# Context's low part read from the PSUM bank, denominators and reciprocals kept in PSUM, ScalarE's copy of the context dropped

### What is the reference?

```python
x  = L0_attn_x                       # (2, 1024, 128), float32
xn = layernorm(x)
# 1: rotary attention, 16 heads of 8;  2: attention of 8 heads of 128, whose values and outputs are mixtures of 8 experts
gate_v, gate_o = top-2 sigmoid gates of xn, per token, head and expert
v    = sum_e gate_v[.., e] * (xn @ v_w[h, e])          # per head h
att  = softmax((xn @ q_w.T) (xn @ k_w.T).T * SCALE)
ctx  = att @ v
out2 = sum_h sum_e gate_o[.., h, e] * (ctx[h] @ o_w[h, e])
return x + attention1(xn) + out2
```

### What was edited?

`ctx_f`, `den` and `rden` leave SBUF. ScalarE makes only `ctx_hi`; VectorE subtracts it from the context in its PSUM bank, for the last head too, where GpSimd did it. The denominators and their reciprocals are written into the unused columns of the PSUM bank that holds the transposed sums, and that bank is freed after `go` instead of after the denominators. TensorE's next context product waits for `ctx_lo` instead of for `ctx_hi`.

```diff
-        pool.wait_ge(ctx_hi_made, H2)
-        pool.tensor_tensor(ctx_lo[:, :], ctx_f[:, :], ctx_hi[:, :], ALU.subtract).then_inc(ctx_split, 1)
...
             wait(act, ctx_split, s)
-            act.activation(ctx_f[:, :], pv[:, 0:QS], ACT.Copy)
             act.activation(ctx_hi[:, :], pv[:, 0:QS], ACT.Copy).then_inc(ctx_hi_made, 1)
...
                 if s:
-                    pe.wait_ge(ctx_hi_made, s)
+                    pe.wait_ge(ctx_split, s)
...
             n = D_AT["N", h]
             dve.wait_ge(d_filled, n + 1)
-            d = den[:, :].rearrange("p (t a) -> p t a", a=1)
-            dve.tensor_reduce(d, d_at(n)[:, 0:QS].rearrange("p (t k) -> p t k", k=P), AX_X, ALU.add).then_inc(d_freed, 1)
+            bank = d_at(n)
+            den = bank[:, QS:QS + NQ].rearrange("p (t a) -> p t a", a=1)
+            rden = bank[:, QS + NQ:QS + 2 * NQ].rearrange("p (t a) -> p t a", a=1)
+            then(dve.tensor_reduce(den, bank[:, 0:QS].rearrange("p (t k) -> p t k", k=P), AX_X, ALU.add))
+            then(dve.reciprocal(rden, den))
+            all_gates = gates[:, CELLS_V * E2:].rearrange("p (t c) -> p t c", t=NQ)
+            dve.tensor_tensor(go[:, :, :], all_gates[:, :, h * E2:(h + 1) * E2], rden.broadcast_to([P, NQ, E2]),
+                              ALU.mult).then_inc(d_freed, 1)
             dve.wait_ge(d_freed, n + 1)
-            then(dve.reciprocal(rden[:, :], den[:, :]))
-            all_gates = gates[:, CELLS_V * E2:].rearrange("p (t c) -> p t c", t=NQ)
-            then(dve.tensor_tensor(go[:, :, :], all_gates[:, :, h * E2:(h + 1) * E2],
-                                   rden[:, :].rearrange("p (t a) -> p t a", a=1).broadcast_to([P, NQ, E2]), ALU.mult))
...
         def split_context(s):
 
             dve.wait_ge(ctx_hi_made, s + 1)
-            dve.tensor_tensor(ctx_lo[:, :], ctx_f[:, :], ctx_hi[:, :], ALU.subtract).then_inc(ctx_split, 1)
+            dve.tensor_tensor(ctx_lo[:, :], pv[:, 0:QS], ctx_hi[:, :], ALU.subtract).then_inc(ctx_split, 1)
...
-            if 0 < s < H2:
+            if s:
                 split_context(s - 1)
```

More of the change, by code:

```diff
@@ L225, in build @@
     p_sum = sb(mid, "p_sum", [P, WIDE])
-    ctx_f = sb(mid, "ctx_f", [P, QS])
     ctx_hi, ctx_lo = sb(mid, "ctx_hi", [P, QS], F32R), sb(mid, "ctx_lo", [P, QS], F32R)
-    den, rden = sb(mid, "den", [P, NQ]), sb(mid, "rden", [P, NQ])
     go = sb(mid, "go", [P, NQ, E2])
@@ L233, in build @@
     xo_t, o_t = sb(mid, "xo_t", [P, QS]), sb(mid, "o_t", [P, QS])
-    mid_bytes = 4 * (2 * NT * P + ACT_TILES * E2 // 2 * P + 3 * BATCH * P + WIDE + 3 * QS + 2 * NQ + NQ * E2
+    mid_bytes = 4 * (2 * NT * P + ACT_TILES * E2 // 2 * P + 3 * BATCH * P + WIDE + 2 * QS + NQ * E2
                      + 2 * E2 * P + 2 * CELLS * E2 + 3 * QS)
```

### Where does the old version spend its time?

One profiled execution on the slowest core, in us unless ns is written; L12 is line 12 of the kernel. 1 busy time (PEld: TensorE's weight loads), 2 busy tenths in 40 slices (PEclk: granted clock), 3 DMA queues, 4 the chain that ended last, 5 costly groups with the idle time before them and its releaser, 6 DMA issues.

```text
span 307.6 us, 4511 instructions; the slowest of 8 cores (302.5 to 307.6 us)
## 1 busy us (share of the span) xinstructions
PE 271.6 (88%) x1508; PEld 208.8 (68%) x1508; DVE 247.0 (80%) x619; ACT 158.8 (52%) x390; POOL 172.1 (56%) x115
## 2 busy tenths in 40 slices
PE   6459299899999899999989989989989989999953
PEld 5449277565656556788778778778768868788932
DVE  4859959799976464677898898898898898888885
ACT  1024257588796967464653653643643643553500
POOL 8437804603080085079848849849849849558910
PEclk9796859799999999999999999999999999999987
DMA  6830000001000010221021021021011002001000
GB/s 125 149 85 3 0 0 0 2 1 64 6 2 0 0 70 1 67 73 68 1 70 68 0 71 69 0 70 68 0 69 70 0 0 71 1 0 70 0 0 17
DMA packets 7638, 11.03 MB, mean 36 GB/s; under 512 B 2752, under 2 KB 5440, under 8 KB 7616
## 3 DMA queue, kind: packets, MB, share of 16 engines
q1 hardware_dynamic: 7616, 10.75, 12.0%
HBM read 10.62 MB, written 0.13 MB: 35 GB/s over the span
## 4 chain that ended last, share of the span: by engine, by line
PE 66%; DVE 23%; SPq 3%; DMA 3%; ACT 3%; issue 2%; DVEq 0%
PE psum L761 12%; PE psum L763 11%; PE psum L762 11%; PE psum L864 8%; PE psum L927 6%; PE psum L912 6%; PE psum L776 5%; DVE go L1182 3%; DVE v_f L1144 3%; DMA wo_s<-in_wo_t 3%; DVE acc L1144 3%; DVE ctx_lo L1199 2%; DVE m_pad L1171 2%; ACT q_t L572 2%; PE psum L825 2%
## 5 line engine op out<-in xcount | busy, mean ns | idle before, releaser
L586 ACT ACTIVATE prod<-psum,gates 128x128 f32<-128x128 f32 x192 | 54.9, 372 | 54.4 <-PE psum L763 54.4
L1144 DVE SCALAR_TENSOR_TENSOR v_f<-psum,gates,v_f 128x128 f32<-128x128 f32 x256 | 69.5, 342 | 6.5 <-PE psum L763 6.5
L761 PE MATMUL psum<-wv_hi,x_hi 128*128 128x512 f32 x128 | 56.7, 443 | 3.1 <-DVE den L1178 2.1
L763 PE MATMUL psum<-wv_lo,x_hi 128*128 128x512 f32 x128 | 50.4, 394 | 0.0
L762 PE MATMUL psum<-wv_hi,x_lo 128*128 128x512 f32 x128 | 50.3, 393 | 0.0
L1119 DVE TENSOR_REDUCE max_pad<-psum 128x1 f32<-128x1024 f32 x32 | 38.6, 1217 | 9.8 <-PE psum L776 9.4
L622 ACT ACTIVATE prob<-psum 128x512 f32<-128x512 f32 x64 | 34.6, 597 | 15.3 <-PE psum L927 15.0
L393 POOL TENSOR_TENSOR wv_lo<-raw_v,wv_hi 128x1024 fp32r<-128x1024 f32 x8 | 19.4, 2428 | 38.9 <-ACT wv_hi L552 29.6
L1142 DVE TENSOR_SCALAR v_f<-psum,gates 128x128 f32<-128x128 f32 x64 | 19.5, 346 | 24.2 <-PE psum L763 24.0
L1144 DVE SCALAR_TENSOR_TENSOR acc<-psum,go,acc 128x128 f32<-128x128 f32 x128 | 34.5, 342 | 2.4 <-PE psum L763 2.3
L423 POOL TENSOR_TENSOR part<-prod 128x768 f32<-128x768 f32 x16 | 29.5, 1842 | 11.8 <-ACT prod L586 11.8
(11 more groups left out here) (149 smaller groups left out, 527.1 us busy)
## 6 DMA issues: line engine op xcount, KB each, us to landing
raw_v<-in_wv SPq DMA_DIRECT2D x8, 512.0 KB, 3.3
raw_o<-in_wo SPq DMA_DIRECT2D x8, 512.0 KB, 3.2
wqk_s<-in_wqk SPq DMA_DIRECT2D x1, 1024.0 KB, 12.6
x_all<-in_x SPq DMA_DIRECT2D x2, 256.0 KB, 3.3
w_in_s<-in_w_in SPq DMA_DIRECT2D x1, 256.0 KB, 6.1
b_in_s<-in_b_in SPq DMA_DIRECT2D x1, 192.0 KB, 6.2
out<-acc SPq DMA_DIRECT2D x1, 128.0 KB, 1.8
bo_s<-in_bo SPq DMA_DIRECT2D x1, 64.0 KB, 8.7
```

Of the source, the lines that this page charges most:

```text
L586: ins = act.activation(prod[:, t, e, :], bank[:, e * P:(e + 1) * P], ACT.Copy, scale=gates[:, col:col + 1])
L761: pe.matmul(bank, l_hi, r_hi, start=True, stop=False)
L763: return pe.matmul(bank, l_hi, r_lo, start=False, stop=True)
L1144: ins = dve.scalar_tensor_tensor(out=outs[side], in0=src, scalar=g, in1=outs[side], op0=ALU.mult, op1=ALU.add)
```

### How long did it take before?

| what | value |
|---|---|
| time, median of three runs | 309.03 us |
| span of the profiled execution, slowest core (its own time: the first to the last instruction) | 307.6 us |
| spans of the eight cores | 302.5 to 307.6 us |
| mean granted TensorE clock of the eight cores, share of full speed | 0.950 to 0.960 |
| busy: PE, PEld, DVE, ACT, POOL | 88%, 68%, 80%, 52%, 56% |
| chain that ended last, by engine | PE 66%, DVE 23% |
| in that chain: DVE `go`, DVE `ctx_lo` | 3%, 2% |
| VectorE's copy of 128x256 out of PSUM and its add of 128x256 with an operand in PSUM (lines 1211, 1217) | 416 ns each |
| TensorE's wait for VectorE's `acc` before the last head's outputs (298.09 us) | 1.78 us |
| GpSimd's `ctx_lo` of the last head (line 460), from 294.65 us | 0.73 us |

### What happened to the run time?

The kernel now needs 2.8% less time.

The kernel takes 300.70 us after the change (median of four runs, 300.44 to 300.87) against 309.31 us before on the same chip (four runs, 308.95 to 309.73): the ratio is 0.9721, 95% interval 0.9707 to 0.9736. It is faster by 8.6 us.

What follows compares the result with a forecast made beforehand. TensorE was taken as the bound in the second attention's steps, stalling on VectorE. 309.0 less 6.8 (waits) less 0.7 (restarts) plus 0.45 (last head's ctx_lo) gave about 302.0 us, range 300.4 to 304.6.

Steps and rivals of the forecast that it cites:

- Two SBUF operands wait for GpSimd, one in PSUM does not: At ctx_lo and go on VectorE: two SBUF operands wait for GpSimd's instruction; an operand in PSUM avoids that.
- The operands in PSUM give back 0.8 us at ctx_lo and 1.5 us at go: On VectorE, ctx_lo falls to about 0.42 us, giving back 0.8; go falls to about 0.2, giving back 1.5.
- The later release of the bank costs little: Denominators' bank: freed some 0.4 us after the denominators, which end 0.8 us earlier, so TensorE's wait mostly goes.
- Restarts after eleven waits: 0.7 us: On TensorE: no longer restarting the matmul pipeline after each of eleven stalls saves perhaps 0.7 us together.
- Little gained in the last step: Last step: little gained, since the sums of probabilities after go wait for the same GpSimd work.
- The last head's ctx_lo on VectorE costs 0.45 us at the end: Last head: ctx_lo moves from GpSimd to VectorE, behind the acc update TensorE waits for; about 0.45 us more.
- ScalarE's copy is off the path: On ScalarE: the dropped copy of the context is off the path; no term in the sum.
- The way to the other side, 316 us, if go still waited and held the bank: go still waits for GpSimd, holding the bank; five steps lose about 1.45 us each, 316 us; slower given 0.06.

### Why was the prediction right, and where its terms were off?

The main cause of the 8.6 us: before the change two short VectorE instructions with both operands in SBUF waited for GpSimd. The subtraction that makes ctx_lo, the low part of a head's context, stood behind a GpSimd add, 1.21 us instead of 0.41. So go, the output gates times the reciprocals of the denominators, came up after GpSimd's split of the next weights had begun and waited too, 1.70 us instead of 0.17. TensorE stood for the PSUM banks that VectorE freed late: 4.7 us for the one that the query maximum m_pad reads and 2.1 us for the one with the denominators. With ctx_lo's part of the change alone (its operand in PSUM, go's operands in SBUF) the kernel took 300.9 us, the whole gain; with the old operands and only GpSimd's two instructions cut to a column of each tile it took 299.6.

- *Two SBUF operands wait for GpSimd, one in PSUM does not.* Right. After the change ctx_lo and go run beside GpSimd's instructions in 0.41 and 0.17 us, and with go's part of the change alone go started 0.8 us inside the split and still took 0.17. With the reciprocals in SBUF and go moved 0.2 us behind the start of the split, go took 2.19 us and the kernel 315.3. The Trainium skill, "SBUF — State Buffer", section "Who interferes with whom", says that a VectorE instruction with two SBUF inputs contends with a GpSimd instruction that reads SBUF, and that the order of issue decides which of the two blocks. The trace agrees: with both operands in SBUF go took 2.42 us where it started with the split, and 0.18 us where it started just ahead of it.
- *The operands in PSUM give back 0.8 us at ctx_lo and 1.5 us at go.* The sizes were right, 0.80 and 1.53 us, but the 1.5 us was credited to the wrong operand; this step failed. go's operand was not needed for the gain: with only the reciprocals in SBUF, go started 0 to 0.03 us ahead of the split and took 0.17 us, because ctx_lo no longer held it up. With go's part of the change alone the kernel took 306.3 us, 3 us of the 8.6. What the operand in PSUM buys is that the order no longer matters: in the changed kernel go starts in some steps 0.01 or 0.02 us behind the split and is not held.
- *The later release of the bank costs little.* Small, but the sum had it at nothing: a weight load of TensorE still waits about 0.35 us for go in each of six steps, 2.1 us in all. With ctx_lo's part alone, where the bank is freed after the denominators as before the change, that wait is gone and the six steps took 129.1 us instead of 130.4. The two kernels' times are the same all the same, as the stretch behind the six steps was longer there (the last step 8.58 us against 8.36, from there to the store 10.11 against 9.34).
- *Restarts after eleven waits: 0.7 us.* Mis-sized. The six steps gave 8.18 us. Of this 6.7 us is idle time, and the rest, 1.45 us or 0.13 us for each wait, is that the same 657 matmuls are busy for 130.35 us instead of 131.80. That is net of what the later release cost: with ctx_lo's part alone they are busy for 129.12.
- *Little gained in the last step.* Right: it gave 0.27 us. The three sums of probabilities behind go took 4.76 us from the start of the first to the end of the last after the change and 4.46 before, again beside a GpSimd split (3.24 us after, 3.44 before).
- *The last head's ctx_lo on VectorE costs 0.45 us at the end.* The time did not show it: the stretch from the last transposes to the store became 0.15 us shorter on the slowest cores. From the last acc before the subtraction to the last acc of all, the median of the eight cores is 7.3 us against 7.5. The added subtraction is there: the first matmul behind it starts 0.39 us after that acc, not 0.15. But on the slowest cores the first six matmuls of this stretch ran at a granted clock of 0.52 before the change, and the first four ran at 1.00 after it. With ctx_lo's part alone, which has the same subtraction, the median is 8.0 us; where the last twelve matmuls stood at 0.50 throughout, the stretch took 8.14 us there and 7.86 before the change, 0.28 longer. So the missing cost was in the main a matter of the clock, and luck for the time. Why the clock fell later was not tried.
- *ScalarE's copy is off the path.* Right: with the copy put back the kernel took 300.4 us.
- *The way to the other side, 316 us, if go still waited and held the bank.* It did not happen here, but the case exists: 315.3 us with the reciprocals in SBUF and go second. That the two figures are close is luck. The working behind the 316 does not come out: the values 1.9 us later, less the 0.94 us that each wait for m_pad had taken, is about 0.96 us for each of five steps and not 1.45, about 314 us. In the run the price was a wait of 2.1 us in five steps, and the rest a granted clock of 0.50 behind some of them, which the prediction had not counted.

The terms that were off (restarts 0.7 low, last step 0.3, end 0.6) all lay on the same side, 1.6 us together. The kernel before took 309.3 us beside the changed one, not the 309.0 that the sum starts from, which takes 0.3 of it back: the time came out 1.3 us below the 302.0 forecast.

### What carries over to other kernels?

When a short VectorE instruction with two operands in SBUF has a length that varies between steps, lay its end beside GpSimd's ends. If they agree, try one operand in PSUM, or a shorter GpSimd instruction; both freed it here. Look for the first of a row of such waits: removing that one alone brought the second instruction ahead of GpSimd and gave the whole gain. Such a win can hang on 10 ns. An operand in PSUM takes the instruction out of the race, though beside ctx_lo's it gained nothing in the median here, and holding the bank for it cost TensorE 1.2 us in six steps.

### What did the runs show of the hardware that was not expected?

- Where go and GpSimd's split start within 0.03 us of each other, the order decides between 0.17 and 2.42 us for an instruction of sixteen columns. With only ctx_lo's operand in PSUM it fell against go once in forty steps (five on each of eight cores).
- The instruction that waits is shown as busy from its own start, so the wait appears as a long instruction (1.70 us for sixteen columns) and not as idle time.
- With the reciprocals in SBUF and go second, a wait of 2.1 us on TensorE was followed by 3.1 us at a granted clock of 0.50 (1.2 of 2.4 GHz) in one step; behind the waits of the next two steps it was 1.00. Before the change the waits of 0.9 us within the steps left the clock at 1.00.
